# Conditioned attention on one Trainium2 core: the order of GpSimd's paddings and the place of the norm weights' product

## The chip, the cores and the metric

The kernel runs on 1 core of one Trainium2 chip. The metric is device time in microseconds for the whole program; the kernel before has a median of 1005.19 us over 3 runs. All the line numbers are those of the kernel before, as the profile prints them. Engines are named as in the profile: PE is TensorE (PEld its weight loads), DVE VectorE, ACT ScalarE, POOL GpSimd, SP the engine that issues the DMAs.

## The reference, cut to what matters

The program has four layers on `x` of 4 batches x 256 tokens x 256 columns: a GRU (256 steps in sequence), a causal attention over its states, an attention that is conditioned on an embedding, and a mixture-of-experts feed-forward. The change lies in the third, and its first instruction is moved into the end of the second.

```python
def _L0_cond2_ref(x, emb, W_emb, b_emb, g_norm, W_qkv, g_q, g_k, W_out):
    scale, shift = jnp.split(emb @ W_emb + b_emb, 2, axis=-1)
    xn = _rms_norm(x, g_norm) * (1.0 + scale) + shift
    q, k, v = heads_of(xn @ W_qkv)
    q = _rms_norm(q, g_q)
    k = _rms_norm(k, g_k)
    logits = jnp.einsum('bhqd,bhkd->bhqk', q, k) * d ** (-0.5)
    attn = jax.nn.softmax(logits, axis=-1)
    o = side_by_side(attn @ v)
    return o + o @ W_out
```

Both norm weights multiply the same scores, so the kernel multiplies `g_q` and `g_k` with each other once ("the norm weights' product") and puts the product on the keys alone.

## The kernel before, in words

**Staging.** Four blocks of code follow each other: `gru_block`, `attention_block`, `adaln_block` (the conditioned attention) and `ffn_block`. In each block every engine has an instruction stream of its own, tied to the others by semaphores; at the end of a block all engines meet, so that no engine begins the next block before all have ended the last (in the profile such a wait names line 667 at the end of `attention_block` and line 1256 at the end of `adaln_block`). The order on each engine is written out by hand; no planner sets it.

**Tiles.** The 1024 tokens are 8 tiles of 128 rows (`TILES`), 2 per batch (`TC`). For every tile `adaln_block` does this:

- DVE sums the squares of the rows (`squared`, line 1665), ACT takes the root (line 1607), DVE inverts it and scales the rows, `xn` (`scaled`, lines 1672 and 1677, a `tensor_scalar` of 128x256 fp32 for each tile, `xn_ready`).
- PE turns `xn` (line 1390), ACT puts on gain and shift (`conditioned`, line 1587), DVE makes the fp16 part `x_hi` (`halved`, line 1661), and POOL the remainder `x_lo` (`rest`, line 1765, `xlo_ready`).
- PE projects to queries and keys, then to values (line 1397). ACT squares the queries and keys into `sq` (line 1621), DVE sums them by head (line 1728), ACT takes the root (line 1626), DVE inverts it (line 1734) and multiplies it on (line 1739, `qk_ready`).
- POOL splits queries and keys into fp16 slots of `q_rows` and `k_rows`, and multiplies the keys by the product of the norm weights: the loop from line 1776, with lines 1779, 1781, 1784, 1788, 1791. Then it makes `x_lo` of the tile two further on.
- PE turns `q_rows` and `k_rows` (line 1415) and, from step 4 on, scores them; weights, values and output follow.

The loop over `STEPS` is a software pipeline: step `t` projects tile `t`, turns rows of tile `t - 2`, and `x` of tile `t + 2`.

**Who has which tile early.** The first batch (tiles 0 and 1) is scaled, turned and conditioned at the end of `attention_block`, where POOL's last instruction is `x_lo` of tile 0 (line 1206) and PE fills its wait with products of no use (line 942). `adaln_block` begins on DVE with `squared(1)`, `halved(1)`, `scaled(1)`: squares of tiles 2 and 3, `x_hi` of tile 1, `xn` of tiles 2 and 3. PE's `x_turned(2)` waits for the first of these two `xn`; DVE does the head sum of tile 0 (line 1728) only behind both.

**POOL at the start of `adaln_block`.** This is the stream that the change reorders:

```python
            pool.wait_ge(w_in, 16 * len(ADALN_LOADS))
            nc.gpsimd.tensor_tensor(g_both[:], gqk[:, 0:D], gqk[:, D:2 * D], ALU.mult).then_inc(g_ready, 1)
            nc.gpsimd.memset(q_rows[:, 0:TILES // 2, :, 3 * SLOT:], 0.0).then_inc(pads, 1)
            rest(1)
            nc.gpsimd.memset(k_rows[:, 0:TILES // 2, :, 3 * SLOT:], UNIT).then_inc(pads, 1)
            nc.gpsimd.memset(q_rows[:, TILES // 2:, :, 3 * SLOT:], 0.0).then_inc(pads, 1)
            nc.gpsimd.memset(k_rows[:, TILES // 2:, :, 3 * SLOT:], UNIT).then_inc(pads, 1)
```

The four `memset`s fill the last quarter of every head's slots (the padding), 1024 fp16 elements in each partition at a time: one for queries and one for keys, of the first four tiles and of the last four. PE waits for `pads` of 2 before it turns rows of tiles 0 to 3, and of 4 for tiles 4 to 7. `w_in` counts four weight loads that ACT has already waited for in `attention_block` (line 1023).

**DMA.** SP issues the loads of the feed-forward's first weights at the beginning of `adaln_block` (lines 1848 to 1850); the program issues no DMA from POOL.

Of the kernel before, what the change touches and what calls it, by code (L numbers as in the profile page):

```python
# [12 lines left out]
P = 128  # L13
# [4 lines left out]
ALU = mybir.AluOpType  # L18
AX = mybir.AxisListType

B, T, D = 4, 256, 256
J = D // P
NT = B * T
TILES = NT // P
HALF = 512
H2, DH2 = 16, 16
TC = T // P
# [619 lines left out]
def attention_block(nc, dram, held, wq, wq_part, gp, q_part, x1, adaln, rows, k_made, k_kept, k_out, kh, k_in,  # L647
# [19 lines left out]
    with ExitStack() as ctx:  # L667
# [59 lines left out]
        def w_part(n, pr, q):  # L727

            if n == "o":
                return wo_part[:, pr % 2, q]  # L730
            return (w_odd if pr % 2 else w_first)[:, ("k", "v").index(n), q]
# [413 lines left out]
        @block.gpsimd  # L1145
        def _(pool):
            big_use = []

            def split(n, pr):

                pp = pr % 2
                pool.wait_ge(raw_in[pp], 16 * (pr // 2 + 1))
                nc.gpsimd.tensor_scalar(w_part(n, pr, 0), raw[:, pp, raw_at[n]], raw_scale[n], 0.0,
                                        ALU.mult, ALU.add)
                if n == "k":
                    nc.gpsimd.tensor_scalar(k_bias[:, pp, :], raw[:, pp, 3 * W:3 * W + 2], KS * HS, 0.0,
                                            ALU.mult, ALU.add)
                if n == "o":
                    nc.gpsimd.tensor_scalar(v_bias[:, pp, :], raw[:, pp, 3 * W + 2:3 * W + 4], OS, 0.0,
                                            ALU.mult, ALU.add)  # L1160
                if big_use:
                    pool.wait_ge(w_split[big_use[-1][0]], splits(*big_use[-1]))
                big_use.append((n, pr))
                nc.gpsimd.tensor_scalar(big[:], raw[:, pp, raw_at[n]], raw_scale[n], 0.0,
                                        ALU.mult, ALU.add).then_inc(w_written, 1)
                pool.wait_ge(w_written, len(big_use))
                nc.gpsimd.tensor_tensor(w_part(n, pr, 1), big[:], w_part(n, pr, 0),
                                        ALU.subtract).then_inc(w_split[n], 1)

            def weights(u):  # L1170
                pool.wait_ge(rinv_ready, u + 1)
                for tc in range(TC):
                    c = slice(tc * P, (2 * tc + 1) * P)
                    a = nc.gpsimd.tensor_scalar(probs[:, u % 2, c], probs[:, u % 2, c],  # L1174
                                                rinv[:, u % 2, tc:tc + 1], 0.0, ALU.mult, ALU.add)
                a.then_inc(p_ready, 1)

            split("o", 0)
            split("v", 1)
            weights(0)  # L1180
            for u in range(units):
                _, b, pr, e = unit(u)
                if u + 1 < units:
                    weights(u + 1)
                if left_query(u - 1) is not None:
                    n = left_query(u - 1)
                    h, c = left[n]
                    src = q_raw[:, n % 2, :].rearrange("p (b t) -> p b t", b=B)
                    pool.wait_ge(q_read, n + 1)
                    nc.gpsimd.tensor_copy(q_part[:, 0, h, :, :, c], src).then_inc(q_hi, 1)  # L1190
                    pool.wait_ge(q_hi, n + 1)
                    nc.gpsimd.tensor_tensor(q_part[:, 1, h, :, :, c], src, q_part[:, 0, h, :, :, c],
                                            ALU.subtract).then_inc(q_split, 1)
                if e == 0 and b == 0 and pr + 1 < pairs:
                    if pr:
                        pool.wait_ge(k_ready, 2 * pr)
                    split("k", pr + 1)
                if e == 1 and b == 1 and pr + 1 < pairs:
                    if pr:
                        pool.wait_ge(op_done, 2 * B * pr)  # L1200
                    split("o", pr + 1)
                if e == 1 and b == 2 and pr + 2 < pairs:
                    pool.wait_ge(v_psum, values_of(pr, B - 1))
                    split("v", pr + 2)
            pool.wait_ge(adaln["xhi_ready"], 1)
            nc.gpsimd.tensor_tensor(rows["x_lo"][:, :, 0:P], x32[:, 0], rows["x_hi"][:, :, 0:P],
                                    ALU.subtract).then_inc(adaln["xlo_ready"], 1)


ADALN_LOADS = ("gqk", "wqkv", "wout", "ident")  # L1210
# [3 lines left out]
def adaln_buffers(nc, stack, place):  # L1214

    held = ahead(nc, stack, "adaln", {
        "wqkv": [P, J, 3 * D], "gqk": [P, 2 * D], "wout": [P, J, D], "ident": [P, P]},
        ("w_in", "eps_ready", "ss_ready", "rms_ready", "rstd_ready", "xn_ready", "xt_psum", "x32_ready",
         "xhi_ready", "xlo_ready"), place)
    for name, shape, dt in (("emb", [P, 4, B], F32), ("gain", [P, J, B], F32), ("ss", [P, TILES], F32),  # L1220
                            ("rms", [P, TILES], F32), ("rstd", [P, TILES], F32), ("epst", [P, 2], F32),
                            ("w_hi", [P, J, 3 * D], FP16), ("w_lo", [P, J, 3 * D], FP16)):
        held[name] = stack.enter_context(nc.sbuf_tensor(f"{name}_adaln", shape, dt))
    return held
# [7 lines left out]
def adaln_block(nc, dram, held, rows_kept, x1, yT, ffn, load_ahead):  # L1232
# [15 lines left out]
    UNIT = 64.0  # L1248
    SLOT, WIDE = DH2, 4 * DH2
# [6 lines left out]
    with ExitStack() as ctx:  # L1256
        def sb(name, shape, dt=F32):
            return ctx.enter_context(nc.sbuf_tensor(name, shape, dt))

        def sem(name):  # L1260
            return ctx.enter_context(nc.semaphore(name))

        emb, gain, ss = held["emb"], held["gain"], held["ss"]
        gqk, wout, ident = held["gqk"], held["wout"], held["ident"]
        w_hi, w_lo = held["w_hi"], held["w_lo"]
        ident16 = sb("ident16", [P, P], FP16)
        g_both = sb("g_both", [P, D])
        epst, rms, rstd = held["epst"], held["rms"], held["rstd"]
        xn, x_hi, x_lo = rows_kept["xn"], rows_kept["x_hi"], rows_kept["x_lo"]
        x32 = sb("x32", [P, 2, J, P])  # L1270
        qk = sb("qk", [P, 2, 2 * D])
# [7 lines left out]
        k_rows = sb("k_rows", [P, TILES, H2, WIDE], FP16)  # L1279
# [15 lines left out]
        o_bank = (x_bank, qk_bank)  # L1295

        w_in = held["w_in"]
        ident_ready, pads, g_ready = (sem(n) for n in ("ident_ready", "pads", "g_ready2"))
        ss_ready, rms_ready, rstd_ready, xn_ready, xt_psum, x32_ready, xhi_ready, xlo_ready = (held[n] for n in (
            "ss_ready", "rms_ready", "rstd_ready", "xn_ready", "xt_psum", "x32_ready", "xhi_ready", "xlo_ready"))  # L1300
        qk_psum, v_psum, v_done = (sem(n) for n in ("qk_psum2", "v_psum2", "v_done"))
# [460 lines left out]
        def _(pool):  # L1762
            def rest(i):
                pool.wait_ge(xhi_ready, i + 1)
                nc.gpsimd.tensor_tensor(x_lo[:, :, tile_cols(i)], turned_rows(i),
                                        x_hi[:, :, tile_cols(i)], ALU.subtract).then_inc(xlo_ready, 1)

            pool.wait_ge(w_in, 16 * len(ADALN_LOADS))
            nc.gpsimd.tensor_tensor(g_both[:], gqk[:, 0:D], gqk[:, D:2 * D], ALU.mult).then_inc(g_ready, 1)
            nc.gpsimd.memset(q_rows[:, 0:TILES // 2, :, 3 * SLOT:], 0.0).then_inc(pads, 1)  # L1770
            rest(1)
            nc.gpsimd.memset(k_rows[:, 0:TILES // 2, :, 3 * SLOT:], UNIT).then_inc(pads, 1)
            nc.gpsimd.memset(q_rows[:, TILES // 2:, :, 3 * SLOT:], 0.0).then_inc(pads, 1)
            nc.gpsimd.memset(k_rows[:, TILES // 2:, :, 3 * SLOT:], UNIT).then_inc(pads, 1)
            pool.wait_ge(g_ready, 1)
            for i in range(TILES):
                pool.wait_ge(qk_ready, i + 1)
                for slot in (0, 2):
                    nc.gpsimd.tensor_copy(slots(q_rows, i)[:, :, slot, :],
                                          heads_of(qk[:, i % 2, 0:D])).then_inc(q_hi, 1)  # L1780
                nc.gpsimd.tensor_tensor(qk[:, i % 2, D:2 * D], qk[:, i % 2, D:2 * D], g_both[:],
                                        ALU.mult).then_inc(kg_ready, 1)
                pool.wait_ge(q_hi, 2 * i + 2)
                nc.gpsimd.tensor_tensor(slots(q_rows, i)[:, :, 1, :], heads_of(qk[:, i % 2, 0:D]),
                                        slots(q_rows, i)[:, :, 0, :], ALU.subtract).then_inc(q_lo, 1)
                pool.wait_ge(kg_ready, i + 1)
                for slot in (0, 1):
                    nc.gpsimd.tensor_copy(slots(k_rows, i)[:, :, slot, :],
                                          heads_of(qk[:, i % 2, D:2 * D])).then_inc(k_hi, 1)
                pool.wait_ge(k_hi, 2 * i + 2)  # L1790
                nc.gpsimd.tensor_tensor(slots(k_rows, i)[:, :, 2, :], heads_of(qk[:, i % 2, D:2 * D]),
                                        slots(k_rows, i)[:, :, 0, :], ALU.subtract).then_inc(k_lo, 1)
                if i + 2 < TILES:
                    rest(i + 2)
# [447 lines left out]
```

## Time and profile before

| | us |
|---|---|
| runs | 1004.52, 1005.19, 1008.53 |
| median | 1005.19 |
| the profiled execution, its own time | 1004.68 |
| its span, first to last instruction | 1002.9 |
| PE busy in the span | 936.9 (93%) |
| DVE, ACT, POOL busy | 694.7, 590.8, 581.0 |
| mean granted TensorE clock | 0.779 of full speed |

The profiled execution's time is 1.78 us more than its span; that is work ahead of its first and behind its last instruction. Times inside the trace are counted from the span's start. `adaln_block` lies from 658.8 to about 773 us. A busy share is an average: what the change is worth must be read from the stretch in which it acts, from what each engine waited for there.

### The profile page before, as it was taken

The page shows a single profiled execution, that of the slowest core. Times are in us where ns is not written, and L with a number is a line of the kernel's source. Part 1 is how long each engine was busy: PE and PEld are TensorE (multiplying, and loading weights), DVE is VectorE, ACT ScalarE, POOL GpSimd, SP SyncE. Part 2 cuts the span into 40 slices and gives each one's busy share as a digit, 9 for nine tenths or more (in the row PEclk, how much of TensorE's full clock was granted, in tenths as well). Part 3 has the DMA queues.
Part 4 walks back from the last instruction along what each step waited for, and adds up shares of the span by engine and source line. Part 5 has one row for each costly group of instructions (what it writes and reads, how often), then busy time and mean ns, then how long its engine had stood idle before and what let it go on. Part 6 is the DMA issues. An engine that isn't in the chain of part 4 may idle for free. (4 is left out here: it accounts for less than half of the span.)

```text
span 1002.9 us, 37736 instructions
## 1 busy us (share of the span) xinstructions
PE 936.9 (93%) x15017; PEld 754.5 (75%) x15017; DVE 694.7 (69%) x2755; ACT 590.8 (59%) x2049; POOL 581.0 (58%) x1274
## 2 busy tenths in 40 slices
PE   3899999999999999998999999877898999999997
PEld 3799999999999999987888888644455566565654
DVE  5887777777777777775667677688872766566665
ACT  4666666666666666666777777757874333323232
POOL 2666766666666666665677766368203555565562
PEclk8555555555555555557999999999999999999999
DMA  9101111111111111113222231010000143333331
GB/s 368 49 14 25 25 25 25 20 19 25 25 25 24 22 17 25 25 35 93 72 73 73 73 127 41 21 41 1 2 2 17 51 130 113 111 123 119 125 111 43
DMA packets 79803, 58.99 MB, mean 59 GB/s; under 512 B 64886, under 2 KB 70776, under 8 KB 79116
## 3 DMA queue, kind: packets, MB, share of 16 engines
q1 hardware_dynamic: 78588, 56.45, 19.4%
q8 instruction: 120, 1.97, 0.8%
q14 instruction: 55, 0.45, 0.1%
q10 hardware_dynamic: 1040, 0.13, 0.1%
HBM read 47.33 MB, written 8.98 MB: 56 GB/s over the span
## 5 line engine op out<-in xcount | busy, mean ns | idle before, releaser
L577 POOL COPY gp<-hq 128x16 f16<-128x16 f16 x256 | 68.2, 266 | 153.3 <-DVE hq L541 153.2
L1960 PE MATMUL fb<-wq_part 128*128 128x512 f16 x672 | 154.3, 379 | 0.5 <-ACT act_g L2028 0.4
L617 POOL TENSOR_TENSOR q_part<-q_raw,q_part 128x64 f16<-128x64 f32 x237 | 112.8, 476 | 19.2
L352 PE MATMUL gq<-gp,wq_part 128*128 128x64 f16 x1422 | 120.6, 242 | 0.0
L280 PE MATMUL gr<-hq,w_one 128*128 128x4 f16 x2048 | 118.0, 166 | 0.0
L1960 PEld LDWEIGHTS fb<-wq_part 128*128 128x128 f16 x672 | 65.6, 98 | 68.7 <-issue 0.9
L336 PE MATMUL gq<-gp,raws 128*128 128x64 f16 x1440 | 115.3, 237 | 0.0
L2038 ACT ACTIVATE h_hi<-hT 128x512 f16<-128x512 f32 x56 | 35.3, 630 | 132.0 <-DVE hT L2103 132.0
L390 ACT ACTIVATE r_scan<-gr 128x8 f32<-128x8 f32 x256 | 46.3, 181 | 110.8 <-PE gr L280 110.7
L615 POOL CAST q_part<-q_raw 128x64 f16<-128x64 f32 x237 | 110.2, 465 | 0.4
L352 PEld LDWEIGHTS gq<-gp,wq_part 128*128 128x128 f16 x1422 | 94.5, 132 | 0.0
L280 PEld LDWEIGHTS gr<-hq,w_one 128*128 128x128 f16 x2048 | 94.1, 103 | 0.0
L524 DVE TENSOR_REDUCE z_sum<-gz 128x8 f32<-128x16 f32 x256 | 44.8, 175 | 69.2 <-PE gz L280 68.7
L1174 POOL TENSOR_SCALAR probs<-probs,rinv 128x128 f32<-128x128 f32 (+1 forms) x128 | 52.8, 425 | 63.1 <-DVE rinv L1068 63.1
L336 PEld LDWEIGHTS gq<-gp,raws 128*128 128x128 f16 x1440 | 82.7, 122 | 0.0
L1832 POOL TENSOR_SCALAR wq_part<-wf_ffn 128x512 f16<-128x512 f32 (+1 forms) x56 | 29.7, 530 | 89.6 <-PE fa L1970 64.1
L280 PE MATMUL gr<-hq,w_two 128*128 128x4 f16 x1024 | 68.5, 171 | 12.1 <-DVE hq L536 9.3
L280 PEld LDWEIGHTS gr<-hq,w_two 128*128 128x128 f16 x1024 | 47.0, 107 | 43.4 <-DVE hq L536 29.9
L1970 PE MATMUL fa<-wq_part,h_hi 128*128 128x256 f16 x448 | 76.4, 273 | 2.4 <-DVE h_lo L2106 2.3
L969 ACT ACTIVATE probs<-k_made,least 128x128 f32<-128x128 f32 (+1 forms) x128 | 57.2, 447 | 32.4 <-DVE least L1060 32.4
L393 ACT ACTIVATE z_gate<-z_sum 128x8 f32<-128x8 f32 x256 | 53.3, 208 | 38.3 <-DVE z_sum L524 3.1
L413 ACT ACTIVATE q_raw<-gq,shared 128x64 f32<-128x64 f32 x237 | 74.2, 313 | 0.0
(289 smaller groups left out, 2752.3 us busy)
## 6 DMA issues: line engine op xcount, KB each, us to landing
wf_ffn<-in_wf SPq DMA_DIRECT2D x28, 384.0 KB, 3.1
kh<-k_kept SPq DMA_DIRECT2D x16, 480.0 KB, 3.5
k_kept<-k_made SPq DMA_DIRECT2D x59, 128.0 KB, 2.8
raw_attn<-in_pairs SPq DMA_DIRECT2D x8, 770.0 KB, 4.3
cw_of<-cw_rows SPq DMA_DIRECT2D x9, 512.0 KB, 3.6
shared<-in_wq SPq DMA_DIRECT2D x1, 2056.0 KB, 11.9
q_part<-in_wk SPq DMA_DIRECT2D x1, 2048.0 KB, 15.9
cw_of<-cw_rows SPq DMA_DIRECT2D x4, 448.0 KB, 3.6
```

Of the source, the lines that this page charges most:

```text
L280: mm = pe.matmul(out, w[:, j, rows], src, start=False, stop=False, skip_group_check=True)
L336: mm = pe.matmul(q_bank[1 - t % 2][:, B * QB:2 * B * QB] .rearrange("p (b t) -> p b t", b=B), wk_part[:, w, k, j * P:(j + 1) * P], gp[:, g ...
L352: mm = pe.matmul(q_bank[t % 2][:, 0:B * QB].rearrange("p (b t) -> p b t", b=B), wq_part[:, w, c, j * P:(j + 1) * P], gp[:, g, j, :, h * QB ...
L393: nc.scalar.activation(z_gate[:], z_sum[:], ACT.Sigmoid, scale=1.0 / GS).then_inc(z_ready, 1)
L413: nc.scalar.activation(q_raw[:, m % 2, :], q_bank[t % 2][:, 0:B * QB], ACT.Identity, bias=wq[:, c, J * P:J * P + 1], scale=1.0 / GS).then_ ...
L577: nc.gpsimd.tensor_copy(gp[:, :, :, :, t].rearrange("p q j b -> p q (j b)"), hq[:, nxt, :, 2::3]).then_inc(h_stored, 1)
L615: nc.gpsimd.tensor_copy(q_part[:, 0, h, :, :, c], src).then_inc(q_hi, 1)
L617: nc.gpsimd.tensor_tensor(q_part[:, 1, h, :, :, c], src, q_part[:, 0, h, :, :, c], ALU.subtract).then_inc(q_split, 1)
L969: a = nc.scalar.activation(probs[:, u % 2, c], logits[:, u % 2, c], ACT.Exp, bias=least[:, u % 2, tc:tc + 1], scale=-1.0, accum_out=rsum[: ...
L1174: a = nc.gpsimd.tensor_scalar(probs[:, u % 2, c], probs[:, u % 2, c], rinv[:, u % 2, tc:tc + 1], 0.0, ALU.mult, ALU.add)
L1960: mm = pe.matmul(dst[:], w[:, c % 2, cols], y[:, j, halves[hf]], start=(n == 0), stop=(n == 3 * J - 1))
L1970: mm = pe.matmul(acc[i // 2][:, i % 2 * D:(i % 2 + 1) * D], h[:, u % 2, k * P:(k + 1) * P], w[:, c % 2, 4 * P:6 * P], start=(c == 0 and n ...
```

## The change

The product of the norm weights moves to the end of POOL's stream in `attention_block`, in front of `x_lo` of tile 0, and is written over the first half of `gqk`; the tensor `g_both` (256 fp32 columns) is gone. At the start of `adaln_block` POOL then fills the padding of queries and keys of the first four tiles, makes `x_lo` of tile 1, waits until `xn_ready` is 4 (both tiles of the second batch are scaled), and fills the padding of the last four tiles. Work is neither added nor left out; there is one new wait on POOL (`xn_ready`), and the wait for `w_in` moves with the product.

```diff
@@ attention_block, end of POOL's stream @@
+            pool.wait_ge(adaln["w_in"], 16 * len(ADALN_LOADS))
+            nc.gpsimd.tensor_tensor(adaln["gqk"][:, 0:D], adaln["gqk"][:, 0:D], adaln["gqk"][:, D:2 * D],
+                                    ALU.mult).then_inc(adaln["g_ready"], 1)
             pool.wait_ge(adaln["xhi_ready"], 1)
             nc.gpsimd.tensor_tensor(rows["x_lo"][:, :, 0:P], x32[:, 0], rows["x_hi"][:, :, 0:P],
                                     ALU.subtract).then_inc(adaln["xlo_ready"], 1)
@@ adaln_block @@
-        g_both = sb("g_both", [P, D])
+        g_both = gqk[:, 0:D]
@@ adaln_block, start of POOL's stream @@
-            pool.wait_ge(w_in, 16 * len(ADALN_LOADS))
-            nc.gpsimd.tensor_tensor(g_both[:], gqk[:, 0:D], gqk[:, D:2 * D], ALU.mult).then_inc(g_ready, 1)
             nc.gpsimd.memset(q_rows[:, 0:TILES // 2, :, 3 * SLOT:], 0.0).then_inc(pads, 1)
+            nc.gpsimd.memset(k_rows[:, 0:TILES // 2, :, 3 * SLOT:], UNIT).then_inc(pads, 1)
             rest(1)
-            nc.gpsimd.memset(k_rows[:, 0:TILES // 2, :, 3 * SLOT:], UNIT).then_inc(pads, 1)
+            pool.wait_ge(xn_ready, 2 * TC)
             nc.gpsimd.memset(q_rows[:, TILES // 2:, :, 3 * SLOT:], 0.0).then_inc(pads, 1)
             nc.gpsimd.memset(k_rows[:, TILES // 2:, :, 3 * SLOT:], UNIT).then_inc(pads, 1)
             pool.wait_ge(g_ready, 1)
```

The rest of the diff moves the semaphore `g_ready` to where both blocks reach it, and drops the `[:]` behind `g_both`.

## Rows read from the trace of the kernel before

**Rows 1.** The page: its part 1, and the clock line of part 2

```profile
PE 936.9 (93%) x15017; PEld 754.5 (75%) x15017; DVE 694.7 (69%) x2755; ACT 590.8 (59%) x2049; POOL 581.0 (58%) x1274
...
PEclk8555555555555555557999999999999999999999
```

**Rows 2.** Busy time by stretch: PE, PEld, DVE, ACT, POOL, then clock, DMA share, GB/s

```profile
661.00:664.20 3.20, 0.30 (x3) 0.01 (x1) 3.20 (x2) 0.27 (x1) 3.01 (x4) 1.00 0.74 253
```

**Rows 3.** Who waited for whom, 658.8 to 667 us: total, times, longest

```profile
PE cb L1390 <- DVE wq_part L1677: 2.9, 1, 2.9
POOL q_rows L1779 <- DVE qk L1739: 2.6, 1, 2.6
```

**Rows 4.** Timeline of DVE, 658.8 to 665.8 us: start, duration, engine, line

```profile
658.87 0.95 DVE L1665 CUSTOM_DVE_ANT_0 squares<-x 128x256 f32<-128x256 f32 x1 [0.55 <-PEq L667]
...
659.75 0.41 DVE L1665 CUSTOM_DVE_ANT_0 squares<-x 128x256 f32<-128x256 f32 x1
...
660.10 0.48 DVE L1661 CAST wq_part<-wq_part 128x256 f16<-128x256 f32 x1
...
660.74 3.41 DVE L1677 TENSOR_SCALAR wq_part<-x,rstd_adaln 128x256 f32<-128x256 f32 x1
664.07 0.33 DVE L1677 TENSOR_SCALAR wq_part<-x,rstd_adaln 128x256 f32<-128x256 f32 x1
664.33 0.67 DVE L1728 TENSOR_REDUCE ss<-sq 128x32 f32<-128x512 f32 x1
665.39 0.35 DVE L1734 RECIPROCAL rstd<-rms 128x32 f32<-128x32 f32 x1 [0.39 <-ACT rms L1626]
```

**Rows 5.** Timeline of POOL, 657.8 to 667 us

```profile
658.81 0.72 POOL L1769 TENSOR_TENSOR g_both<-shared 128x256 f32<-128x256 f32 x1 [0.34 <-POOLq L667]
659.48 0.96 POOL L1770 MEMSET q_rows<- 128x1024 f16 x1
660.66 0.67 POOL L1765 TENSOR_TENSOR wq_part<-wq_part 128x256 f16<-128x256 f32 x1 [0.23 <-DVE wq_part L1661]
661.27 0.96 POOL L1772 MEMSET k_rows<- 128x1024 f16 x1
662.16 0.96 POOL L1773 MEMSET q_rows<- 128x1024 f16 x1
663.05 0.96 POOL L1774 MEMSET k_rows<- 128x1024 f16 x1
666.61 1.19 POOL L1779 CAST q_rows<-qk 128x256 f16<-128x256 f32 x2 [2.60 <-DVE qk L1739]
```

**Rows 6.** Line 1093 on DVE, POOL idle: ns min/median/max, first and last start

```profile
L1093 DVE TENSOR_SCALAR wq_part<-x,rstd_adaln x2: 349/351/353, 655.1 to 655.3; 128x256 f32<-128x256 f32 x2
```

**Rows 7.** Timeline of ACT, start of the conditioned attention

```profile
660.68 0.60 ACT L1621 ACTIVATE sq<-turn 128x512 f32<-128x512 f32 x1 [0.17 <-PE turn L1397]
```

**Rows 8.** Timeline of DVE and POOL later in the same stretch, both at work

```profile
667.47 0.68 DVE L1728 TENSOR_REDUCE ss<-sq 128x32 f32<-128x512 f32 x1
...
668.44 0.66 POOL L1784 TENSOR_TENSOR q_rows<-qk,q_rows 128x256 f16<-128x256 f32 x1
668.53 0.35 DVE L1734 RECIPROCAL rstd<-rms 128x32 f32<-128x32 f32 x1 [0.39 <-ACT rms L1626]
```

**Rows 9.** Timeline of POOL and DVE, end of the attention before it

```profile
652.28 0.68 DVE L1076 SCALAR_TENSOR_TENSOR x<-acc,x 128x512 f32<-128x512 f32 x1
653.00 0.42 DVE L1083 CUSTOM_DVE_ANT_0 squares<-x 128x256 f32<-128x256 f32 x1
...
657.81 0.67 POOL L1206 TENSOR_TENSOR wq_part<-wq_part 128x256 f16<-128x256 f32 x1 [5.67 <-DVE wq_part L1142]
```

**Rows 10.** The chain that ended last, in order of time: 12 products of the feed-forward

```profile
792.06 2.59 PE fb L1960 x12
```

**Rows 11.** Busy time by stretch, as in group 2, where the granted clock changes

```profile
10.00:20.00 10.00, 6.41 (x118) 5.74 (x116) 7.44 (x19) 2.40 (x9) 1.39 (x2) 0.88 0.99 416
20.00:30.00 10.00, 5.35 (x148) 4.99 (x148) 7.59 (x36) 6.71 (x27) 4.83 (x12) 0.50 0.52 200
```

More of the change, by code:

```diff
@@ L1217, in adaln_buffers @@
         "wqkv": [P, J, 3 * D], "gqk": [P, 2 * D], "wout": [P, J, D], "ident": [P, P]},
-        ("w_in", "eps_ready", "ss_ready", "rms_ready", "rstd_ready", "xn_ready", "xt_psum", "x32_ready",
+        ("w_in", "g_ready", "eps_ready", "ss_ready", "rms_ready", "rstd_ready", "xn_ready", "xt_psum", "x32_ready",
          "xhi_ready", "xlo_ready"), place)
@@ L1297, in adaln_block @@
         w_in = held["w_in"]
-        ident_ready, pads, g_ready = (sem(n) for n in ("ident_ready", "pads", "g_ready2"))
+        ident_ready, pads, g_ready = sem("ident_ready"), sem("pads"), held["g_ready"]
         ss_ready, rms_ready, rstd_ready, xn_ready, xt_psum, x32_ready, xhi_ready, xlo_ready = (held[n] for n in (
@@ L1780, in _ @@
                                           heads_of(qk[:, i % 2, 0:D])).then_inc(q_hi, 1)
-                nc.gpsimd.tensor_tensor(qk[:, i % 2, D:2 * D], qk[:, i % 2, D:2 * D], g_both[:],
+                nc.gpsimd.tensor_tensor(qk[:, i % 2, D:2 * D], qk[:, i % 2, D:2 * D], g_both,
                                         ALU.mult).then_inc(kg_ready, 1)
```

## The prediction

> **What bounds the kernel now.** I read the page first: PE is busy 93% of the span, at half its clock up to about 460 us and near full clock from then on [rows 1]. That share is an average over a GRU, two attentions and a feed-forward, so it says nothing of a few microseconds of the conditioned attention. The view that does is the busy time by stretch: from 661.0 to 664.2 us PE works 0.30 of 3.20 us and ACT 0.27, while DVE and POOL look full [rows 2]. The list of waits names what PE stood for: 2.9 us for DVE's line 1677, the scaling of tile 2; POOL later waits 2.6 us for the first `qk` of line 1739, which is further down the same chain [rows 3].
>
> The timeline of DVE shows that it was not working in that time. The first scaling lasts 3.41 us, the second, of the same shape, 0.33 [rows 4], and the same instruction in the block before, with POOL idle, 0.35 [rows 6]. POOL meanwhile runs `x_lo` of tile 1 and three `memset`s with no gap; the last ends at 663.05 + 0.96 = 664.01, and the scaling that began at 660.74 ends at 664.15, 0.14 later [rows 4, 5]. The cast of line 1661 shows the same on a small scale: the first `memset` ends at 660.44, the cast at 660.58, again 0.14 later. So these two DVE instructions can't run beside POOL's `memset`s, and where POOL's instructions follow each other without a wait, DVE did not come in between them at three boundaries in a row. The rest hangs on the scaling: DVE's head sum at 664.33, root, inverse, `qk`, and POOL's split of tile 0 at 666.61 [rows 4, 5].
>
> From there the block is a pipeline of all four engines with no clock of its own: nothing in it waits for a DMA, and the feed-forward begins at a meeting of all engines. So what the start gains, the end should gain.
>
> **The change, part by part.**
>
> *The product leaves the block's start.* It took 0.72 us on POOL from 658.81, and DVE's first sum of squares beside it took 0.95, where the second, beside a `memset`, took 0.41 [rows 4, 5]. Freed of it, the first should take 0.41 too, about 0.54 us sooner. That time is not yet won: the cast behind it runs into a `memset` (next step).
>
> *Where the product goes.* POOL is idle 5.67 us before line 1206, that is from 652.14 to 657.81 [rows 9]. The product takes 652.2 to about 652.9 of that. Its wait for `w_in` is long met, since ACT waits for the same loads in the unit loop before (line 1023). Queued behind it is only line 1206, which starts at 657.81. Beside it runs DVE's line 1076, which reads one operand from PSUM; the sum of squares that suffers under such a product starts at 653.00, just behind [rows 9]. Cost: between 0 and 0.72 us (a full overlap), and I take 0, as DVE works from 652.28 to 652.96 on an instruction of the other kind.
>
> *Two `memset`s first.* They start 0.89 us apart (662.16 to 663.05) and last 0.96 [rows 5]: queries 658.81 to 659.77, keys 659.70 to 660.66. DVE: from one sum of squares that is not held to the cast behind it are 0.35 us (659.75 to 660.10), so with the first at 658.87 and the second at 659.22 the cast of tile 1 is issued at about 659.57. If it stays out until the second `memset` is done, it ends at 660.66 + 0.14 = 660.80, against 660.58 before. `x_lo` of tile 1 follows 0.08 later, as from 660.58 to 660.66: 660.88 to 661.55.
>
> *The scaling.* It came 0.16 us behind the cast's end (660.58 to 660.74), so it is issued at 660.96. POOL is on `x_lo` until 661.55, and now has to wait for `xn_ready` behind it, so the port is free: the first scaling ends at 661.55 + 0.14 = 661.69, the second 0.25 later (664.15 to 664.40 before) at 661.94. DVE's head sum began 0.07 before the second's end, so it begins at 661.87. Its input `sq` has been ready since 661.28 [rows 7]. **Gain: 664.33 - 661.87 = 2.46 us.** PE's turning of tile 2 gains the same: its wait begins when the value products end, near 661.3, and ends at 661.7.
>
> *Two `memset`s behind the new wait.* They go from 661.94 + 0.08 = 662.02 to 662.02 + 0.89 + 0.96 = 663.87. Behind them in POOL's queue is the split of tile 0, which is due at 666.61 - 2.46 = 664.15. Cover 0.28 us, so they cost nothing; with the cover gone, whatever they are late goes straight onto the split, and PE's row turning, `x_lo` of tile 2 and so on wait for it. The last tiles' padding is needed only for tile 4, far later. DVE in that time does the head sum and the inverse. Later in the block the head sum beside a POOL cast took 0.68 against 0.67, and the inverse beside a POOL `tensor_tensor` 0.35 against 0.35 [rows 4, 5, 8]; I take them as untouched. No row has them beside a `memset`. If only the inverse is held, it ends at 663.87 + 0.14 = 664.01 and began, in effect, at 663.66; from its start to the split it was 1.22 us, so the split comes at 664.88 and the gain is 1.7. If the head sum is held as well, it ends at 664.01 instead of 665.00: gain 1.0. That is the lower end. The upper end: the head sum cannot begin before 661.28, so no order gains more than 3.05.
>
> *The tensor that goes* frees 1 KB in each partition and moves addresses; nothing in the trace depends on them: 0. The change issues no DMA and moves none past another; SP's queue is as before.
>
> Where row and page differ: the row says that DVE stayed out over `x_lo` and three `memset`s. The Trainium skill, page SBUF — State Buffer, section Who interferes with whom, says that VectorE's two-port modes share a port pair with GpSimd, and that whoever issues first holds it for one whole instruction, the other being blocked until that one ends. By this sentence the scaling would have got in at 661.33, behind `x_lo`, and the stall would have been 0.6 us, not 3.1; the measurement decides. Its use here is the rival below in which DVE does come in between.
>
> **Sum.** 1004.68 - 2.46 = 1002.2 us for the profiled execution. The median stands 0.51 above it, so I expect a median of 1002.7 us: 0.25% faster, which is under the 0.5% that a measurement of this kernel can tell from no change.
>
> **The rivals.**
>
> *DVE comes in between two `memset`s* (0.20). For: `x_lo` of tile 1 started as soon as the cast had ended, so the port does change hands when POOL has to wait. Against: three boundaries without it. Then the cast runs at about 659.8, the keys' `memset` ends near 660.9, and the scaling gets in there rather than behind `x_lo`: the head sum starts at about 661.4, gain 2.9, median 1002.3. This is the page's rule above, at work in the new order.
>
> *The deferred `memset`s hold DVE's sum or inverse* (0.10): gain 1.0 to 1.7, median about 1003.9. For: they now stand exactly beside both. Against: rows 8.
>
> *The gain is lost further on* (0.12): some engine had slack at this place and the pipeline falls back into the old pace. Median 1005.2. For: POOL is the busiest engine for only the first tiles, later DVE's row maxima are. Against: POOL's 2.6 us wait is the last slack before it runs without a gap, and nothing in the block starts from outside the chain.
>
> *Slower* (0.03): the granted clock. An earlier, denser start could bring TensorE down in the stretch after it. For: early in the run the clock falls from 0.88 to 0.50 of full speed, with PE busy 6.41 us of 10 before and while it falls [rows 11]. Against: from 476 us on every slice of the page shows 9 [rows 1], through stretches far denser than this one. Price: twelve products of the feed-forward take 2.59 us at full clock [rows 10]; at half of it they take 2.59 more. So one such dozen at 1.2 GHz cancels the change, two give 1005.19 - 2.46 + 5.18 = 1007.9 us, and from three on, 1010.5 us, it would be told from no change.
>
> **How the numbers follow.** The forecast as worked out has 0.55. Low end: the largest gain, 1005.19 - 3.05 = 1002.1, less the 0.67 us by which the lowest run lies under the median: 1001.4. High end: the rival without gain and the same 0.67 us upwards: 1005.9. The highest of the three runs lies 3.34 us above the median, but a median that high is the less likely part of the two in ten left out. Every case but the slower one lies within 0.5% of 1005.19 (1000.2 to 1010.2); the spread of runs, wider upwards, leaves 0.04 to each side and a slip of a part of the gain makes no difference to that: faster 0.04, same 0.92, slower 0.04.
>
> **What would show it.** Right: the first scaling lasts about 0.7 us instead of 3.41 and the head sum starts near 661.9; PE's wait for line 1677 falls from 2.9 to about 0.4 us; two `memset`s begin near 662.0; the split of tile 0 starts near 664.15 with POOL's wait before it down to 0.3; the first sum of squares takes 0.41. The start of the feed-forward and the end of the span come 2.4 to 2.5 us earlier. Wrong: a scaling that is still held for 2 us or more, a head sum or inverse of over 1 us, a split of tile 0 that begins the moment the last `memset` ends, or a shift at 664 us that is gone at the block's end.

## The result, and the profile after

| | before | changed |
|---|---|---|
| median of 12 runs, us | 1007.48 | 1002.73 |
| lowest, highest | 1004.38, 1009.72 | 1001.94, 1006.53 |
| profiled execution: time, span | 1004.68, 1002.9 | 1002.74, 1000.9 |
| mean granted clock in it | 0.779 | 0.776 |

The ratio is 0.996 with a 95% interval of 0.9945 to 0.9976. The changed kernel's median is where it was forecast (1002.7). The difference of the medians, 4.75 us, is not: it was to be 2.5. The median of before rose from 1005.19 over the 3 runs shown to 1007.48 over 12, and half of its runs lie at 1008.5 to 1009.7. So there are two things to explain: what the change moved, and what moves the runs by 4 us. That the median was met to 0.03 us is partly luck, as the section on the prediction works out.

The start of the conditioned attention in the changed kernel, DVE (timeline; start, duration, engine, line; to be read beside [rows 4]):

```profile
658.40 0.42 DVE L1668 CUSTOM_DVE_ANT_0 squares<-x 128x256 f32<-128x256 f32 x1 [0.54 <-PEq L667]
...
659.10 1.22 DVE L1664 CAST wq_part<-wq_part 128x256 f16<-128x256 f32 x1
...
660.42 0.80 DVE L1680 TENSOR_SCALAR wq_part<-x,rstd_adaln 128x256 f32<-128x256 f32 x1
...
661.13 0.34 DVE L1680 TENSOR_SCALAR wq_part<-x,rstd_adaln 128x256 f32<-128x256 f32 x1
661.40 0.67 DVE L1731 TENSOR_REDUCE ss<-sq 128x32 f32<-128x512 f32 x1
662.46 0.35 DVE L1737 RECIPROCAL rstd<-rms 128x32 f32<-128x32 f32 x1 [0.39 <-ACT rms L1629]
```

And POOL, as in [rows 5], the first row as in [rows 9]:

```profile
651.64 0.73 POOL L1206 TENSOR_TENSOR shared<-shared 128x256 f32<-128x256 f32 x1
...
658.32 0.96 POOL L1771 MEMSET q_rows<- 128x1024 f16 x1 [0.32 <-POOLq L667]
659.21 0.96 POOL L1772 MEMSET k_rows<- 128x1024 f16 x1
660.39 0.67 POOL L1768 TENSOR_TENSOR wq_part<-wq_part 128x256 f16<-128x256 f32 x1 [0.23 <-DVE wq_part L1664]
661.53 0.95 POOL L1775 MEMSET q_rows<- 128x1024 f16 x1 [0.47 <-DVE wq_part L1680]
662.42 0.95 POOL L1776 MEMSET k_rows<- 128x1024 f16 x1
663.67 1.19 POOL L1781 CAST q_rows<-qk 128x256 f16<-128x256 f32 x2 [0.30 <-DVE qk L1742]
```

Two traces must be laid on each other at a common event, since the block begins 0.47 us earlier in this one (658.40 against 658.87); over all the traces of this case its start lies anywhere from 658.40 to 660.34. I take DVE's first sum of squares. The first scaling is down from 3.41 to 0.80 us. The head sum starts 3.00 us behind that event instead of 5.46, and POOL's split of tile 0 5.27 us instead of 7.74: gains of 2.46 and 2.47. POOL waits 0.30 us before the split, so the two late paddings are covered, by hardly more than forecast (0.28). PE's wait for line 1680 (1677 before) is 0.4 us instead of 2.9.

Not all of it reaches the end. The span shrank by 2.0 us, 0.47 of which was there before the block began and is no work of the change. From the head sum to 700 us the block runs 2.93 us earlier than before, from 704 us on 1.95. What lies between is in the busy time by stretch of the changed kernel (columns as in [rows 2]; the clock is the third from the right):

```profile
697.00:700.00 3.00, 1.46 (x22) 1.14 (x23) 2.74 (x6) 2.21 (x4) 2.92 (x7) 1.00 0.00 0
700.00:703.00 3.00, 3.00 (x28) 2.39 (x27) 2.09 (x4) 2.25 (x3) 3.00 (x4) 0.50 0.00 0
```

The granted clock fell to 0.50 of full speed (1.2 GHz) from 700.0 to 703.4 us, behind a stretch in which PE worked 1.46 of 3 us; the groups of eight row turnings of line 1415 (1418 there) that take 0.61 us at full clock took 0.99 to 1.06. That cost 0.98 us. The kernel before has the same weak stretch 3 us later and stayed at 1.00:

```profile
700.00:703.00 3.00, 1.54 (x23) 1.22 (x24) 2.75 (x6) 2.21 (x3) 2.92 (x7) 1.00 0.00 0
```

### The profile page after: what moved, and what is told of

Its sections match the earlier page's. It is cut to its first block and busy times, and to the rows that moved or that the text cites. A ratio compares the mean times of both kernels' runs of the same rounds, so it can differ in the third digit from the quotient of the medians.

```text
span 1000.9 us, 37736 instructions
## 1 busy us (share of the span) xinstructions
PE 938.4 (94%) x15017; PEld 755.9 (76%) x15017; DVE 691.8 (69%) x2755; ACT 592.0 (59%) x2049; POOL 581.8 (58%) x1274
```

## The experiments

Theory A: DVE's cast and scaling stay out for as long as POOL's instructions follow each other without a wait. Its rivals: one POOL instruction is the most that they are held (the rule that the prediction cites); or what mattered was the product. Theory B: the half clock and the 4 us between runs have one cause, a clock that drops behind weak stretches of TensorE (stretches in which it works about half of the time or less) and is no work of the change. Its rival: the drops come with the change, or whatever TensorE does. The paddings are abbreviated in the diffs, which are against the changed kernel except where they say otherwise. The kernels ran in three groups, each on a chip of its own; each group had the kernel before beside it (medians 1005.79, 1005.86 and 1005.37 us over 31, 26 and 29 runs). A ratio is the kernel's median to that of the kernel before beside it, with its 95% interval.

### The parts of the change, one by one

**The product alone.** POOL's old order, the product still moved ahead:

```diff
-            memset(k_rows, first four tiles)
             rest(1)
-            pool.wait_ge(xn_ready, 2 * TC)
+            memset(k_rows, first four tiles)
```

> The changed kernel with POOL's old order at the start of the conditioned attention (query padding, x_lo of tile 1, then three paddings, no wait on xn_ready); only the product of the norm weights stays moved. Measured is the start of DVE's head sum of tile 0 counted from the start of its first sum of squares: 5.46 us before, 3.00 in the changed kernel. Theory (DVE's cast and scaling stay out for as long as POOL's instructions follow each other without a wait): the scaling is held through x_lo and all three paddings, which now end at 4.45, so the head sum starts at about 4.8; the scaling itself lasts over 3 us; the time is 0.7 us under the kernel before. Rival (the port changes hands after each instruction): the scaling gets in behind x_lo, the head sum starts as soon as its input is there, at about 2.5, and the product alone brings 3 us.

Measured (DVE of this kernel, timeline):

```profile
659.40 0.42 DVE L1668 CUSTOM_DVE_ANT_0 squares<-x 128x256 f32<-128x256 f32 x1 [0.54 <-PEq L667]
...
660.74 3.25 DVE L1680 TENSOR_SCALAR wq_part<-x,rstd_adaln 128x256 f32<-128x256 f32 x1
...
664.17 0.67 DVE L1731 TENSOR_REDUCE ss<-sq 128x32 f32<-128x512 f32 x1
```

The head sum starts at 4.77 us (664.17 - 659.40). Median 1005.23, ratio 0.9985 (0.9968 to 1.0001). By the trace the product is worth 0.69 us (5.46 - 4.77), and the stall stays; the median alone can't be told from no change.

**The order and the wait alone.** Against the changed kernel, with the product back at the block's head (and taken out of the block before):

```diff
+            pool.wait_ge(w_in, 16 * len(ADALN_LOADS))
+            nc.gpsimd.tensor_tensor(g_both[:], gqk[:, 0:D], gqk[:, D:2 * D], ALU.mult)
             memset(q_rows, first four tiles)
```

> The kernel before with the new order and the new wait on xn_ready, but the product of the norm weights back at the head of the block (and in its own tensor). Theory: both early paddings end 0.67 us later than in the changed kernel, so the cast ends at 2.6, x_lo at 3.35, the head sum starts at about 3.7 from the first sum of squares (5.46 before, 3.00 in the changed kernel): 1.8 us of the 2.46. Rival (order and wait do nothing, the product was what mattered): 5 us or more.

```profile
659.94 0.95 DVE L1665 CUSTOM_DVE_ANT_0 squares<-x 128x256 f32<-128x256 f32 x1 [0.54 <-PEq L667]
...
663.62 0.67 DVE L1728 TENSOR_REDUCE ss<-sq 128x32 f32<-128x512 f32 x1
```

Measured: 3.68 us from the first sum of squares to the head sum; 1.78 of the 2.46 us. Median 1003.9, ratio 0.9974 (0.996 to 0.9988). The parts add up: 0.69 + 1.78 = 2.47.

**Without the new wait.**

```diff
             rest(1)
-            pool.wait_ge(xn_ready, 2 * TC)
             memset(q_rows, last four tiles)
```

> The changed kernel without the wait on xn_ready: POOL runs query padding, key padding, x_lo of tile 1 and the two late paddings with only the wait for the cast between them. Theory: the scaling is issued while x_lo runs and is held through it and both late paddings, to 4.58 from the first sum of squares; the head sum starts at about 4.8 instead of 3.00, and the time loses 1.8 us against the changed kernel. Rival (one instruction is the most that DVE is held): scaling and head sum as in the changed kernel, 3.0, and the wait on xn_ready is of no use.

```profile
658.79 0.43 DVE L1668 CUSTOM_DVE_ANT_0 squares<-x 128x256 f32<-128x256 f32 x1 [0.54 <-PEq L667]
...
660.81 2.57 DVE L1680 TENSOR_SCALAR wq_part<-x,rstd_adaln 128x256 f32<-128x256 f32 x1
...
663.56 0.67 DVE L1731 TENSOR_REDUCE ss<-sq 128x32 f32<-128x512 f32 x1
```

The head sum starts at 4.77 us, as theory A had it. The scaling was issued while `x_lo` ran and stayed out through two more `memset`s, neither of which has anything to do with its data. Median 1004.59, ratio 0.9989 (0.9972 to 1.0006), again not to be told from no change. The wait, which adds nothing but idle time to POOL, is what makes the order work. That one instruction is the most that DVE is held falls.

**Gaps instead of the wait.**

```diff
             memset(q_rows, first four tiles)
+            pool.wait_ge(pads, 1)
             memset(k_rows, first four tiles)
+            pool.wait_ge(pads, 2)
             rest(1)
-            pool.wait_ge(xn_ready, 2 * TC)
+            pool.wait_ge(xlo_ready, 2)
             memset(q_rows, last four tiles)
+            pool.wait_ge(pads, 3)
             memset(k_rows, last four tiles)
```

> The changed kernel without the wait on xn_ready, but with POOL waiting for its own last instruction in front of the key padding, x_lo and both late paddings: a gap of about 0.1 us of POOL between them (the block before shows such a gap, 604.82 to 604.90, between lines 1164 and 1167) and the same work. Theory (back to back is what keeps DVE out; a gap lets it in): the cast gets in behind the query padding and ends at about 1.0, the scaling gets in at the next gap; the head sum starts at 2.4 to 3.0 from the first sum of squares. Rival (DVE simply loses to POOL whatever the gap, and only a long idle time lets it in): as without waits, 4.8 or later.

```profile
658.78 0.43 DVE L1668 CUSTOM_DVE_ANT_0 squares<-x 128x256 f32<-128x256 f32 x1 [0.54 <-PEq L667]
...
659.48 0.33 DVE L1664 CAST wq_part<-wq_part 128x256 f16<-128x256 f32 x1
...
660.13 0.71 DVE L1680 TENSOR_SCALAR wq_part<-x,rstd_adaln 128x256 f32<-128x256 f32 x1
660.76 0.83 DVE L1680 TENSOR_SCALAR wq_part<-x,rstd_adaln 128x256 f32<-128x256 f32 x1
661.52 0.67 DVE L1731 TENSOR_REDUCE ss<-sq 128x32 f32<-128x512 f32 x1
```

```profile
659.72 0.98 POOL L1773 MEMSET k_rows<- 128x1024 f16 x1
660.77 0.67 POOL L1768 TENSOR_TENSOR wq_part<-wq_part 128x256 f16<-128x256 f32 x1
661.50 0.98 POOL L1777 MEMSET q_rows<- 128x1024 f16 x1
```

The cast gets in at once (0.33 us instead of 1.22) and each scaling at the next gap; POOL's instructions start at 658.70, 659.72, 660.77, 661.50 and 662.54, so its gaps are 0.06 to 0.07 us wide. The head sum starts at 2.74 us, the split of tile 0 at 663.79, 5.01 us: 0.26 us better than the change. Median 1003.16, ratio 0.9975 (0.9959 to 0.9991); in its profiled execution, at 1005.22, the clock was at half for 10.2 us from 768.6 on, which cost 3.3 us.

### The cover of the late paddings

**`x_lo` of tile 1 second**, the key padding behind the wait with the two late ones:

```diff
             memset(q_rows, first four tiles)
-            memset(k_rows, first four tiles)
             rest(1)
             pool.wait_ge(xn_ready, 2 * TC)
+            memset(k_rows, first four tiles)
```

> The changed kernel with x_lo of tile 1 right behind the query padding, and the key padding of the first tiles behind the wait on xn_ready with the two late ones. Theory: the cast gets in behind one padding and ends at 1.0 from the first sum of squares, the scalings end at 2.2, the head sum starts with its input at 2.4 to 2.5 (3.00 in the changed kernel). Three paddings now lie behind the wait, 2.24 to 4.98: the cover of 0.28 us is gone and the split of tile 0 starts at about 5.0 instead of 4.7, 0.25 us earlier than the changed kernel's 5.27. Rival (what counts is the head sum alone): the split at 4.7.

Measured, from the first sum of squares at 659.71: head sum at 662.15 (2.44 us), the paddings 661.96 to 664.70, the split at 664.64 with no wait before it (4.93 us; rows overlap by some 0.06 us where POOL has no gap). The cover is gone and the split starts when POOL is free, as theory A had it: 0.34 us won of the 0.56 that the head sum won. Median 1003.14, ratio 0.9975 (0.9961 to 0.9988).

**1.8 us more behind the wait**, the filling of `v` moved up:

```diff
             memset(k_rows, last four tiles)
+            nc.gpsimd.memset(v[:, :, :, DH2:], 1.0).then_inc(pads, 1)
```

> The changed kernel with POOL's filling of v (128x2048 fp32, 1.8 us), which stands behind the loop over the tiles, moved behind the two late paddings. Theory: nothing hides it there: POOL is free for the split of tile 0 at 7.2 us from the first sum of squares instead of 5.27, so the split and all behind it come 1.6 to 1.8 us later, and the median is 1.5 us above the changed kernel's. Rival (POOL's start is not what bounds the first tiles): the head sum and the scores are unchanged and so is the time.

```profile
662.56 0.67 DVE L1731 TENSOR_REDUCE ss<-sq 128x32 f32<-128x512 f32 x1
...
664.62 1.81 DVE L1664 CAST wq_part<-x 128x256 f16<-128x256 f32 x1
```

```profile
662.70 0.95 POOL L1775 MEMSET q_rows<- 128x1024 f16 x1 [0.47 <-DVE wq_part L1680]
663.59 0.95 POOL L1776 MEMSET k_rows<- 128x1024 f16 x1
664.48 1.80 POOL L1777 MEMSET v<- 128x2048 f32 x1
666.24 0.98 POOL L1782 CAST q_rows<-qk 128x256 f16<-128x256 f32 x2
```

The head sum is untouched: it starts 3.00 us (662.56 - 659.56) behind the first sum of squares and lasts 0.67 beside a `memset`, which no row of before had shown. The split starts at 6.68 us, 1.41 later than in the changed kernel; I had written 7.2, which was a sum done wrong: 663.59 + 0.89 + 1.76 = 666.24. A second cost was not foreseen: the cast of tile 2 (0.28 us) is now caught by the long `memset` and lasts 1.81. From 675 to 700 us, 1.39 of the 2.46 us are gone: this kernel is 0.38 us ahead of the kernel before, with a block that began 0.69 later. Behind that a half clock takes 0.66 more, which is no work of the move:

```profile
700.00:703.00 3.00, 2.35 (x23) 1.77 (x24) 2.00 (x5) 2.09 (x3) 2.83 (x7) 0.67 0.00 0
```

Median 1005.54, ratio 0.9996 (0.9983 to 1.001). The rival, that POOL's start doesn't bound, falls; the cost is 1.4 us, a little under the 1.6 to 1.8 that I had written.

### The clock

**One fill.** Products of no use where TensorE stands 1.40 us ahead of the rows of tile 6:

```diff
                     i = t - 2
+                    if t == TILES:
+                        pe.wait_ge(x32_ready, J * TILES)
+                        busy(x_bank, 6)
```

> The changed kernel with six products of no use (128x512 into the bank of the turned x, 1.3 us) on TensorE ahead of the rows of tile 6, where it stands for 1.40 us in the changed kernel. Theory: the half clock from 700 to 703.4 us in the changed kernel's profile follows that weak stretch (PE busy 1.46 of 3 us) and is no work of the change; with the wait filled it does not come there, the shift of 2.9 us against the kernel before is still there at 706 us, and the median falls by 0.5 to 1 us under the changed kernel's 1002.7. Rival (the drop comes with the change, or at random whatever TensorE does): it is still at 700 us, or as often as before, and the median stays.

```profile
697.00:700.00 3.00, 2.57 (x26) 1.37 (x24) 2.75 (x6) 2.20 (x5) 2.87 (x7) 1.00 0.00 0
700.00:703.00 3.00, 2.58 (x36) 1.83 (x36) 2.28 (x4) 3.00 (x4) 3.00 (x4) 1.00 0.00 0
768.00:771.00 3.00, 2.99 (x7) 2.46 (x8) 0.00 (x0) 0.00 (x0) 0.00 (x0) 0.50 0.00 0
```

At 700 us the clock stays up and the 2.75 us of this trace's shift are still there at 770; it then drops at 768, for 3.4 us, and the shift goes to 1.09. Median 1003.5, ratio 0.9972 (0.9961 to 0.9982), not the 1001.7 to 1002.2 expected: the expectation of the place held, that of the time did not.

**Three fills more**, at the end of the block. TensorE is then filled in four waits, with 6, 2, 3 and 4 products; the expectations call this the fills at three places:

```diff
+                    if t == STEPS - 1:
+                        busy(bk[0], 2)
                     batch_out(t // 4 - 3)
...
+            busy(bk[0], 3)
             batch_product(B - 1)
+            busy(bk[0], 4)
```

> As the kernel with the one fill, and also two, three and four such products at the end of the conditioned attention: ahead of the last output turning, ahead of the last output product and behind it, where TensorE waits 0.6, 0.8 and 1.05 us. Theory: the drops of the clock at 768 to 779 us in two of the experiments (1.5 and 3.3 us lost) follow these weak stretches; filled, they come rarely, and the runs gather near 1001.5 to 1002, with the highest of them no longer 3 to 4 us above the lowest. Rival: the drops come anyway, the spread stays, and the fills cost up to 0.5 us where they are longer than the wait.

All 6 runs lie between 1002.54 and 1002.98, where the kernel before spread from 1004.71 to 1010.52 on that chip; median 1002.72 (0.9966, 0.9953 to 0.9979). The clock is at 1.00 from 660 to 990 us. The spread went as theory B had it; the level is 0.7 us above what I wrote. The fills themselves cost 0.12 us: that much of the shift goes at 773 to 775 us in all four traces of filled kernels.

The last four kernels ran on one chip. **The same fills once more:**

> The changed kernel with the three fills once more, beside the changed kernel on the same chip. Theory (the fills keep the clock up): again no run above 1003.5, where the changed kernel has some above 1005, and a median equal to it or up to 0.5 us lower. Rival (the narrow spread of six runs was luck): runs above 1005 here too.

9 runs from 1001.36 to 1002.82, median 1002.14, ratio 0.996 (0.9944 to 0.9975). That is 1.0 us under the changed kernel on the same chip, where I expected up to 0.5. The profile holds a warning on the mean granted clock: it is 0.999 here and 0.776 in the changed kernel's profile, yet both spans are 1000.9 us. The difference lies in the GRU, which ran at full clock in this execution and at half in that one, and in the same time: from 100 to 200 us TensorE did the same work (columns as in [rows 2], this execution first, then the changed kernel's).

```profile
100.00:200.00 100.00, 99.79 (x2483) 92.83 (x2480) 73.48 (x410) 64.51 (x291) 65.68 (x181) 1.00 0.14 23
100.00:200.00 100.00, 99.79 (x2482) 92.86 (x2480) 73.54 (x409) 64.77 (x290) 65.75 (x182) 0.50 0.15 24
```

What a half clock costs depends on the place, and a run's mean can be compared only with runs that had the same clock in the GRU. **The changed kernel once more:**

> The changed kernel once more, on the same chip as the other three. Expected: 1002 to 1003 us for most runs and one or two in ten above 1005; start of the head sum 3.00 us and of the first split 5.27 us behind the first sum of squares, as in its first trace, whatever the clock does; a half clock at another place or at none.

12 runs from 1001.9 to 1006.88, median 1003.14, ratio 0.9975 (0.996 to 0.9991), three of them over 1005.7. Head sum 3.00 and split 5.28 us behind the first sum of squares, though its profiled execution took 1006.88 us. It shows where the time went:

```profile
700.00:703.00 3.00, 3.00 (x34) 2.08 (x31) 1.78 (x4) 2.59 (x3) 2.92 (x4) 0.67 0.00 0
771.00:774.00 3.00, 1.95 (x6) 1.08 (x5) 0.69 (x1) 0.17 (x1) 0.16 (x1) 0.50 0.00 0
774.00:777.00 3.00, 3.00 (x12) 2.73 (x13) 1.09 (x4) 0.45 (x1) 2.92 (x5) 0.50 0.46 131
```

It has both drops, which cost 0.77 and 3.34 us; the second lasts from 770.3 to 780.5 us. **The kernel before with the same fills:**

> The kernel before with the fills of TensorE at the same three places, but its own order of POOL. TensorE still stands for 2.9 us at 661 to 664 us. Theory (part of what the change brings in the median is a drop of the clock less often, because that wait is gone): the highest runs near 1008.5 us remain, since the weak stretch behind which they come is still there; the lowest stay at 1004 to 1005. Rival (the high runs come from the end of the block alone): the runs gather at 1004.5 to 1005.5 with none over 1007.

12 runs from 1003.77 to 1005.85, median 1004.7, ratio 0.9987 (0.9976 to 0.9999). Here my theory falls, the one that this expectation states: the 2.9 us wait at 661 to 664 us is still in this kernel, and no run is above 1006, while 10 of 29 runs of the kernel before beside it are above 1007. The high runs come from the places that were filled, and by the costs in the traces (up to 0.98 us at 700 us, up to 3.3 at the end of the block) above all from the block's end. No run of the kernel before over 1005 us was traced, but the mean granted clock that each run lists agrees: of its 86 runs in the three groups, the 19 at 0.778 or 0.779 lie from 1003.76 to 1006.16 us, the 21 at 0.768 to 0.773 from 1005.93 to 1010.63. The kernel without the new wait had shown that a drop at 663 us cost nothing in the end: its profiled run has the clock at half from 663.8 to 667.3, and its PE falls 1.7 us back there and has caught up by 670.5, since POOL sets the pace of the first tiles.

This kernel and the changed one with the fills are the cleanest measurement of the change: 1004.7 against 1002.14, 2.56 us. From the first sum of squares to the end of the span it is 344.2 us (658.70 to 1002.9) against 341.75 (659.15 to 1000.9), 2.45 us.

**Both improvements:** the same fills, and `x_lo` second.

> The kernel with x_lo of tile 1 second and the fills of TensorE at three places, together. Theory: the split of tile 0 is 0.3 us earlier than in the changed kernel and no half clock comes between 660 and 990 us: runs close together, median 0.3 us under that of the kernel with the fills alone on the same chip, and the fastest by median of all here. Rival (three paddings in a row make trouble of their own, as the longer casts and squares of DVE there show): no gain over the fills alone.

9 runs from 1001.33 to 1003.54, median 1002.06, ratio 0.9958 (0.9942 to 0.9974). From the first sum of squares to the end it takes 341.36 us, 0.39 less than the 341.75 with the fills alone. In the medians that is not to be told apart (1002.06 against 1002.14, where 0.3 was expected). Both filled kernels lie 1.0 to 1.1 us under the changed kernel and over 3 us under the kernel before.

## Why the prediction was right

**The stall and its cause:** right, to 0.01 us. Head sum 3.00 us behind the first sum of squares (worked out: 661.87 - 658.87), split 5.27 (worked out 664.15 - 658.87 = 5.28). The cast did stay out over both early paddings: issued at 0.70, it ended at 1.92 us, as worked out (1.93). The four experiments on order and wait landed on 4.77, 3.68, 4.77 and 2.74 us, where 4.8, 3.7, 4.8 and 2.4 to 3.0 were expected.

**The product:** it runs at 651.64 to 652.37, beside line 1076, which takes 0.68 us as before; cost 0, as taken. "That time is not yet won" was right for the new order, where a padding stands in the way; under the old order it is worth 0.69 us.

**The late paddings:** covered by 0.30 us (forecast 0.28). Head sum and inverse ran beside them untouched, 0.67 and 0.35 us. That rival is out.

**That DVE comes in between two `memset`s:** it does not; the same five instructions with gaps of 0.06 us let it in.

**"The gain is lost further on":** not in the pipeline. The profiled pair kept it to 0.01 us up to 700 us, and with the clock held up 2.45 us arrive at the end.

**The clock:** here an argument failed, though not the number. I set against a drop that every slice of the page from 476 us on shows 9. Those slices are 25 us wide; one with a drop of 3.4 us in it, a mean of 0.93, also shows as 9, as the slices around 700 us of the changed kernel's page do. And I tied the drop to "an earlier, denser start", where it follows a weak stretch that both kernels have. The price was mis-sized too: I priced a drop by products of the feed-forward that take twice as long, 2.59 us for one dozen of them. Measured are 0.66 to 0.98 us at 700 us, 1.5 to 3.3 at the block's end, and nothing to be seen in the GRU. In the profiled pair the drop took back 0.98 us; the block had begun 0.47 earlier, so 1.95 us are left in the span.

**The median of 1002.7:** the mechanism is right, but that the number fits to 0.03 us is luck. The profiled execution was forecast at 1002.2 and took 1002.74, for it lost 0.98 us to the clock and won 0.47 ahead of the block. Those 0.51 us more happen to equal the 0.51 that I had added for the way from the profiled execution to the median.

**The size in the medians:** 4.75 us in 12 runs of each against 2.46 forecast, 2.2 to 2.6 on the third chip (1005.37 to 1003.14, and the filled pair's 2.56). The runs point to the clock for the excess: the kernel before had 6 of 12 runs above 1008 in the first comparison, the changed one 2 of 12 above 1005. No clock is on record for those 12 runs of the kernel before except the profiled one, so this is inferred from its 86 later runs. Whether the change also makes drops at the block's end rarer is open. Later runs had 28 of 86 runs of the kernel before above 1007, and 3 of 12 of the changed one above 1005.7; 12 are too few to say.

## What to carry to other kernels

When a VectorE cast or tensor-by-scalar of SBUF data lasts ten times as long as its like, look at GpSimd beside it: what counted here was whether there was a gap between its instructions, and the stall lasted as long as the whole row of them. Put such fillings behind a wait that VectorE's work releases, or give GpSimd a wait for its own last instruction, and check from the next due time behind them how much may lie there (here 0.3 us). Before believing a gain of 0.3% in a kernel whose runs differ by 0.5%, look at the granted clock in stretches of 3 us, and fill TensorE's waits: here that narrowed the changed kernel's runs from 5 to 1.5 us and made the gain visible.

## What the runs showed of the hardware

VectorE was kept out by GpSimd for 3.25 us over four instructions that followed without a gap, and let in by gaps of 0.06 us; in both cases the held instruction ended 0.14 to 0.15 us behind the GpSimd instruction that it had waited for. A sum of squares with two SBUF operands took 0.95 us beside a GpSimd `tensor_tensor` and 0.42 beside a `memset`; a head sum (0.67 us) and an inverse (0.35) took the same beside a `memset` as without one. The Trainium skill, page SBUF — State Buffer, section Who interferes with whom, says that a VectorE instruction with two SBUF inputs contends with a GpSimd instruction that reads SBUF and not with one that only writes it, and these rows agree. Its sentence that the shared pair is held for one whole instruction would have let VectorE in behind the first, and the measurement says otherwise: VectorE stayed out until GpSimd had a gap.

The granted clock fell from full speed to half for 3.4 us at a time, twice for 10.2 us, right behind stretches in which TensorE had worked 0.8 to 1.7 of 3 us; the same weak stretch (1.54 and 1.46 of 3 us) was followed by a drop in one run and not in another. The cost depends on the place: nothing to be seen in the GRU, 0 at 663 us, 0.66 to 0.98 at 700, 1.5 to 3.3 at 768 to 780. None of the four profiles with fifteen products in four waits has a drop between 660 and 990 us; of the ten profiles without all of them nine have one, and only that of the kernel before has none.
